# A macaron block on eight cores: the order of feed-forwards and norms, the queues of the first weights, and where zero products stand

## The chip, the cores and the metric

The kernel runs on the eight NeuronCores of one Trainium2 chip. Each core works on one sequence of 512 tokens of 128 features with its own copy of all weights, and no core waits for another. The metric is the device time in microseconds (us) of the slowest core.

## The reference

The block is x = x + 0.5·FFN(norm(x)), then x = x + Attention(norm(x)), then x = x + 0.5·FFN(norm(x)) with the same feed-forward weights, all in float32:

```python
def ffn(x):                       # weights are int8 values in int32, scale 1/127
    h = silu(x @ wg.T) * (x @ wu.T)      # 128 -> 384
    return h @ wd.T                      # 384 -> 128
def attention(x):                 # 16 heads of 64; its own norm with gamma, beta comes first
    q, k, v = split(norm(x) * gamma + beta @ w_qkv.T)
    sim = causal(q * 64**-0.5 @ k.T)
    return softmax(sim) @ v @ w_out.T + b_out
```

## The kernel before

Each engine has an instruction list written out by hand; the order of the calls in the source is the order of the engine, and semaphores tie the engines together. The 512 tokens are two chunks of 256 (CHUNKS, CT), each of two tiles of 128.

**First feed-forward.** SP issues all loads on one DMA queue: the two chunks of x, the three thirds of the feed-forward weights (gate, up, down: load_ffn), gamma and beta, then the attention weights. DVE (VectorE) does bn_stats, bn_aggr and the variance of a chunk (norm), GpSimd (POOL) the power of -0.5 (factors), DVE the scaling (normed). TensorE (PE) transposes the chunk (ffn_input), ScalarE (ACT) copies it rounded (input_hi), DVE takes the remainder (input_lo), and gate_up multiplies both halves with gate and up, for one of three hidden tiles at a time. ACT applies SiLU (silu), DVE multiplies by the up half (hidden), PE multiplies by the down weights (down), DVE adds to x (ffn_add). ACT also rounds the int weights (weights_hi) and the four blocks of query and key weights (qk_weights_hi); POOL takes their remainders (qk_weights_lo).

**Attention.** PE transposes a normed chunk (attn_input), ACT applies gamma and beta, PE makes the first head pair's queries and keys in float32 (early_products), ACT and DVE copy them (early_queries, early_keys), and DVE splits the input into a rounded part and a remainder (attn_split), which every later projection needs. The first of those is the split product, three matmuls each for query and key; here it stands right after scores(1). The steps of attention (scores, maxima, exponentials, recips, normalise, transpose_probs, pair_values, pair_outputs) follow in rounds of two steps, in a fixed order on each engine.

**Second feed-forward.** add_late adds the last head pair's output of chunk 1 and then of chunk 0; the norm, transposes and feed-forward follow with chunk 1 as a (the first) and chunk 0 as b. The last ffn_add releases the last store.

warm(n, bank) is n bfloat16 products of a zero tile with 512 zero columns, whose result nobody reads.

## Time and profile before

| | us |
|---|---|
| median of 3 runs | 125.26 (124.92 to 126.05) |
| profiled execution, whole | 126.11 |
| its span, slowest core (core 3) | 124.3 |
| spans of the eight cores | 121.5 to 124.3 |
| PE busy in the span | 111.8 (90%) |
| DVE, ACT, POOL busy | 75.3, 71.1, 46.8 |

The span goes from the first to the last instruction of a core; the profiled execution's time is 1.8 us above its span. Timelines give start and length of each operation; a matmul row's length holds the time until its result has landed, so neighbouring rows overlap. A float32 matmul is recorded as two instructions.

### The profile page before, as it was taken

To read this page: it belongs to the slowest core of one execution; us is meant where nothing else is said; L and a number is where in the kernel's file an instruction comes from. 1 tells how busy PE (TensorE), PEld (TensorE's weight loads), DVE (VectorE), ACT (ScalarE), POOL (GpSimd) and SP (SyncE) were. 2 spreads that over 40 slices of the span, in tenths; PEclk is the share of its full clock that TensorE was granted. 3 is DMA by queue.
4 is the path that set the end of the run, shared out by engine and by line. 5 is a ranking of instruction groups with operands and counts; after the bars stand their busy time and mean duration, and the time that the engine had idled before them with its cause. 6 is when DMAs were issued, how large, how long until landed. Compare 5 with 4: busy or idle time off the path is not lost.

```text
span 124.3 us, 2461 instructions; the slowest of 8 cores (121.5 to 124.3 us)
## 1 busy us (share of the span) xinstructions
PE 111.8 (90%) x852; PEld 80.9 (65%) x852; DVE 75.3 (61%) x263; ACT 71.1 (57%) x206; POOL 46.8 (38%) x87
## 2 busy tenths in 40 slices
PE   5979668999999999999999999999999988936991
PEld 2349536555737597885669697566868677824990
DVE  0735584687696936629892763987393771248541
ACT  4083954195858892872978195388646393442330
POOL 3523650169195680260349035045707035022000
PEclk9999996899999999999999999999999999999599
DMA  2899500000000000000000000000000000000002
GB/s 86 184 226 256 237 3 0 0 8 0 0 3 0 5 3 0 0 5 0 0 0 0 5 0 0 3 0 8 0 0 0 0 5 0 0 0 0 5 0 84
DMA packets 2316, 3.50 MB, mean 28 GB/s; under 512 B 384, under 2 KB 1408, under 8 KB 2304
## 3 DMA queue, kind: packets, MB, share of 16 engines
q1 hardware_dynamic: 2304, 3.34, 9.6%
q8 instruction: 7, 0.11, 0.4%
q14 instruction: 5, 0.04, 0.1%
HBM read 3.08 MB, written 0.26 MB: 27 GB/s over the span
## 4 chain that ended last, share of the span: by engine, by line
PE 57%; ACT 14%; DVE 13%; DMA 7%; SPq 3%; issue 2%; POOL 1%; ACTq 0%; DVEq 0%
PE bank L758 13%; PE bank L615 11%; PE bank L714 10%; ACT prob L353 8%; DMA wqk<-w_qk 7%; PE bank L781 6%; ACT pt L361 4%; PE bank L653 3%; PE bank L693 3%; DVE bank L517 3%; PE bank L690 3%; PE bank L609 2%; PE bank L611 2%; PE bank L610 2%; DVE bnst L435 2%
## 5 line engine op out<-in xcount | busy, mean ns | idle before, releaser
L275 POOL TENSOR_SCALAR prob<-prob,rrec 128x128 f32<-128x128 f32 (+2 forms) x64 | 32.9, 532 | 43.4 <-DVE rrec L523 43.1
L353 ACT ACTIVATE prob<-bank,negm 128x128 f32<-128x128 f32 (+2 forms) x64 | 33.3, 535 | 19.0 <-DVE negm L517 17.3
L517 DVE CUSTOM_DVE_ANT_0 bank<-bank,mask 128x128 f32<-128x128 f32 (+2 forms) x64 | 29.3, 518 | 0.0
L529 DVE COPY pt<-bank 128x384 f32<-128x384 f32 (+1 forms) x24 | 14.4, 600 | 17.7 <-PE bank L615 17.7
L615 PE MATMUL bank<-ident,prob 128*128 128x128 f32 x160 | 22.0, 276 | 1.1 <-ACT pt L361 1.1
L714 PE MATMUL bank<-k,q 64*128 64x128 f32 (+3 forms) x128 | 21.6, 456 | 0.4
L615 PEld LDWEIGHTS bank<-ident,prob 128*128 128x128 f32 x160 | 18.0, 141 | 4.3 <-ACT pt L361 1.6
L758 PEld LDWEIGHTS bank<-pt,v 128*64 128x64 f32 x288 | 16.1, 137 | 5.1 <-issue 3.1
L758 PE MATMUL bank<-pt,v 128*64 128x128 f32 (+1 forms) x288 | 19.2, 287 | 0.0
L361 ACT ACTIVATE pt<-bank 128x384 f32<-128x384 f32 (+1 forms) x24 | 12.9, 536 | 7.0 <-PE bank L615 7.0
L714 PEld LDWEIGHTS bank<-k,q 64*128 64x128 f32 x128 | 9.7, 186 | 8.5 <-issue 3.4
L353 ACT ACTIVATION_READ_ACCUMULATOR prob<-bank,negm 128x1 f32 x64 | 13.6, 212 | 0.0
L523 DVE RECIPROCAL rrec<-rsum 128x2 f32<-128x2 f32 (+1 forms) x24 | 4.0, 168 | 9.4 <-ACT prob L353 9.4
L781 PE MATMUL bank<-wo,o 128*128 128x128 f32 x64 | 8.9, 282 | 0.2 <-ACT o L375 0.2
L653 PE MATMUL bank<-wdown,h_f 128*128 128x128 f32 x48 | 8.0, 318 | 1.1 <-DVE h_f L471 1.1
L517 DVE DVE_READ_ACCUMULATOR2_ANT negm<- 128x1 f32 x64 | 8.9, 140 | 0.0
L781 PEld LDWEIGHTS bank<-wo,o 128*128 128x128 f32 x64 | 7.9, 191 | 1.5 <-ACT o L375 1.2
L471 DVE TENSOR_TENSOR h_f<-h_f,bank 128x256 f32<-128x256 f32 x12 | 5.0, 421 | 6.5 <-ACT h_f L312 6.2
L241 POOL TENSOR_TENSOR rstd<-vareps,minus_half 128x2 f32<-128x2 f32 x6 | 4.2, 701 | 12.3 <-DVE vareps L446 12.2
L653 PEld LDWEIGHTS bank<-wdown,h_f 128*128 128x128 f32 x48 | 7.3, 226 | 1.6 <-DVE h_f L471 1.5
L620 PE MATMUL bank<-zero_bf 128*128 128x512 bf16 x18 | 6.6, 524 | 1.3 <-POOL zero_bf L233 1.3
L609 PE MATMUL bank<-xa_lo,wqk_hi 128*128 128x512 f32 x14 | 7.4, 528 | 0.3
(70 smaller groups left out, 129.4 us busy)
## 6 DMA issues: line engine op xcount, KB each, us to landing
wqk<-w_qk SPq DMA_DIRECT2D x4, 256.0 KB, 8.3
wffn_i<-w_ffn SPq DMA_DIRECT2D x3, 192.0 KB, 5.0
wv<-w_v SPq DMA_DIRECT2D x2, 256.0 KB, 7.7
wo<-w_o SPq DMA_DIRECT2D x1, 512.0 KB, 6.8
xres<-x SPq DMA_DIRECT2D x2, 128.0 KB, 2.7
out<-xres SPq DMA_DIRECT2D x2, 128.0 KB, 1.7
bout<-b_out SPq DMA_DIRECT2D x1, 128.0 KB, 8.4
vec<-vectors SPq DMA_DIRECT2D x1, 1.0 KB, 4.8
```

What stands on the lines that cost most here:

```text
L275: last = pool.tensor_scalar(cols, cols, stat(rrec, s, i, h), 1.0, ALU.mult, ALU.mult)
L353: last = act.activation(prob[h][:, s % PROBS, cols], b_s[s % 2][h][:, cols], ACT.Exp, bias=stat(negm, s, i, h), scale=-1.0, accum_out=stat ...
L361: act.activation(pt[0][:, s % PTS, 0:cols_of(s)], b_t[0][:, 0:cols_of(s)], ACT.Copy).then_inc(pt_ready[0], 1)
L517: last = dve.tensor_tensor_reduce(tile, tile, mask[:, SEQ - P * (q + 1):], scale=-1.0, scalar=-MASKED, op0=ALU.add, op1=ALU.min, accum_out ...
L529: dve.tensor_copy(pt[1][:, s % PTS, 0:cols_of(s)], b_t[1][:, 0:cols_of(s)]).then_inc(pt_ready[1], 1)
L609: pe.matmul(dst, lhs[0], rhs[1], start=start, stop=False)
L615: last = pe.transpose(dst[:, t * P:(t + 1) * P], src[:, t * P:(t + 1) * P], ident[:, :])
L620: pe.matmul(into[:, :], zero_bf[:, 0:P], zero_bf[:, :], start=True, stop=True)
L653: last = pe.matmul(b_c[f][c][:, CT + t * P:CT + (t + 1) * P], h_f[:, i, t * P:(t + 1) * P], wdown[:, j * P:(j + 1) * P], start=(j, t) == ( ...
L714: last = pe.matmul(b_s[s % 2][h][:, block_cols(s, i)], q_sb[n % 2][half(h), q * P:(q + 1) * P], k_sb[n % 2][half(h), 0:(q + 1) * P], start ...
L758: last = pe.matmul(into[half(h), dst], v_sb[:, g, kt, head * DH:(head + 1) * DH], pt[h][:, s % PTS, src], start=start and kt == 0, stop=st ...
L781: last = pe.matmul(into[:, t * P:(t + 1) * P], o_sb[n % 2][:, q * P:(q + 1) * P], wo[:, n, :], start=start and t == 0, stop=stop and t == ...
```

## The change

**Loads.** ACT issues gate and up on its own DMA queue as its first two instructions; SP keeps down. Gate is rounded by ACT, up by DVE, down by ACT after input_hi(0), each with a semaphore of its own. **First feed-forward.** PE does the rounded products of two hidden tiles before their remainders, and all of chunk 0's gate and up ahead of chunk 1's transposes. On ACT the blocks 0, 1 and 2 of query and key weights move behind SiLUs, block 3 and the value weights into attention; on DVE ffn_add and norm of chunk 0 stand before the last two hidden products of chunk 1, and normed(a) before ffn_add(1); on POOL the two factors pass two weight remainders. **Attention's start.** The two chunks are done one after the other: products and scores(0) of chunk 0, then chunk 1; the transposes go to banks of their own (b_a). Sixteen tiny transposes and three zero products go; two, three, one and three zero products come. **Second feed-forward.** Ten zero products before its first transposes and two behind them; add_late(0) and stats of chunk 0 go ahead of normed(a); chunk b's transposes, gate and up interleave with chunk a's down products, and ffn_add(a) stands before hidden(b, 1).

The core of the diff:

```diff
@@ -212,8 +210,8 @@
 
             for c in range(CHUNKS):
                 load_x(c)
-            for i in range(3):
-                load_ffn(i)
+            cols = slice(2 * HID, 3 * HID)
+            sp.dma_start(wffn_i[:, cols], wffn_d[:, cols]).then_inc(ffn_loaded[2], 16)
             sp.dma_start(vec[:, :], vec_d).then_inc(vectors_loaded, 16)
             load_qk(0)
             load_v(0)
...
-            for i in range(3):
-                qk_weights_lo(i)
+            qk_weights_lo(0)
             for c in range(CHUNKS):
                 factors(CHUNKS + c)
+            qk_weights_lo(1)
+            qk_weights_lo(2)
...
+            for i in range(2):
+                cols = slice(i * HID, (i + 1) * HID)
+                act.dma_start(wffn_i[:, cols], wffn_d[:, cols]).then_inc(ffn_loaded[i], 16)
...
-            weights_hi(0)
-            weights_hi(1)
+            gate_weights()
             input_hi(0)
-            weights_hi(2)
-            qk_weights_hi(0)
+            down_weights()
             silu(0, 0)
             input_hi(1)
             silu(0, 1)
             silu(0, 2)
+            qk_weights_hi(0)
+            for j in range(HJ):
+                silu(1, j)
+            load_table(ACT.Exp)
             qk_weights_hi(1)
-            silu(1, 0)
-            silu(1, 1)
             qk_weights_hi(2)
-            silu(1, 2)
-            load_table(ACT.Exp)
-            qk_weights_hi(3)
-            act.wait_ge(v_loaded[1], 16)
...
             act.wait_ge(vectors_loaded, 16)
             attn_input(0)
+            early_queries(0)
             attn_input(1)
-            early_queries(0)
             early_queries(1)
             exponentials(0, 0)
             exponentials(0, 1)
+            qk_weights_hi(3)
             act.wait_ge(early_done, 5)
             act.activation(q_sb[1][:, :], b_x[:, :], ACT.Copy, scale=SM_SCALE).then_inc(early_q_ready, 1)
             exponentials(1, 0)
             exponentials(1, 1)
+            act.wait_ge(v_loaded[1], 16)
+            act.activation(wv_hi[:, :], wv[:, value_cols(1)], ACT.Copy).then_inc(wv_hi_ready, 1)
             act.wait_ge(early_done, 7)
...
-            for m in (CHUNKS, CHUNKS + 1):
-                input_hi(m)
-                for j in range(HJ):
-                    silu(m, j)
+            a, b = CHUNKS, CHUNKS + 1
+            input_hi(a)
+            silu(a, 0)
+            input_hi(b)
+            silu(a, 1)
+            silu(a, 2)
+            for j in range(HJ):
+                silu(b, j)
...
             normed(0)
+            dve.wait_ge(ffn_loaded[1], 16)
+            dve.tensor_copy(wffn[:, HID:], wffn_i[:, HID:2 * HID]).then_inc(up_weights_ready, 1)
             input_lo(0)
             normed(1)
             hidden(0, 0)
             input_lo(1)
             hidden(0, 1)
             hidden(0, 2)
-            for j in range(HJ):
-                hidden(1, j)
+            hidden(1, 0)
             a, b = CHUNKS, CHUNKS + 1
             ffn_add(0)
             dve.wait_ge(ffn_added, 1)
             norm(a, ATTN_EPS)
+            hidden(1, 1)
+            hidden(1, 2)
+            normed(a)
             ffn_add(1)
             dve.wait_ge(ffn_added, 2)
             norm(b, ATTN_EPS)
-            normed(a)
             normed(b)
...
+            early_keys(0)
+            dve.wait_ge(mask_ready, 2)
+            maxima(0, 0)
+            maxima(0, 1)
+            early_keys(1)
             attn_split(0)
-            early_keys(0)
-            early_keys(1)
             attn_split(1)
-            dve.wait_ge(mask_ready, 2)
-            for s in range(2):
-                maxima(s, 0)
-                maxima(s, 1)
+            maxima(1, 0)
+            maxima(1, 1)
...
             norm(a, FFN_EPS)
-            normed(a)
             add_late(0)
             dve.wait_ge(out_added, LAST + 1)
-            norm(b, FFN_EPS)
-            input_lo(CHUNKS)
-            normed(b)
-            for j in range(HJ):
-                hidden(CHUNKS, j)
-            input_lo(CHUNKS + 1)
-            for j in range(HJ):
-                hidden(CHUNKS + 1, j)
-            for m in (CHUNKS, CHUNKS + 1):
-                ffn_add(m)
+            stats(b)
+            normed(a)
+            moments(b)
+            variances(b, FFN_EPS)
+            a, b = CHUNKS, CHUNKS + 1
+            input_lo(a)
+            normed(2 * CHUNKS + 1)
+            hidden(a, 0)
+            input_lo(b)
+            hidden(a, 1)
+            hidden(a, 2)
+            hidden(b, 0)
+            ffn_add(a)
+            hidden(b, 1)
+            hidden(b, 2)
+            ffn_add(b)
...
                 for part in range(2):
+                    if m == 0 and j == 0:
+                        pe.wait_ge((gate_weights_ready, up_weights_ready)[part], 1)
                     pe.matmul(dst[:, part * CT:(part + 1) * CT], ffn_w(part, j), xT_hi[:, c, :], start=part == 0, stop=False)
...
+            def gate_up(m, *js):
+                for j in js:
+                    gate_up_hi(m, j)
+                for j in js:
+                    gate_up_lo(m, j)
...
-            warm(4, b_x)
-            gate_up(0, 0)
+            warm(2, b_x)
+            gate_up(0, 0, 1)
+            gate_up(0, 2)
             ffn_input(1)
-            gate_up(0, 1)
-            gate_up(0, 2)
             down(0, 0)
+            down(0, 1)
             gate_up(1, 0)
-            down(0, 1)
+            down(0, 2)
             gate_up(1, 1)
             gate_up(1, 2)
-            down(0, 2)
             for j in range(HJ):
                 down(1, j)
...
-            warm(3, b_x)
+            warm(2, b_o)
 
             def attn_input(c):
                 pe.wait_ge(normed_ready, CHUNKS + c + 1)
-                transposes(b_c[0][c], xn[:, CHUNKS + c, :], TC).then_inc(xaT_done, 1)
+                transposes(b_a[c], xn[:, CHUNKS + c, :], TC).then_inc(xaT_done, 1)
...
             attn_input(0)
+            warm(3, b_s[1][0])
+            early_products(0)
+            scores(0)
+            warm(1, b_s[1][0])
             attn_input(1)
-            early_products(0)
+            warm(3, b_s[1][0])
             early_products(1)
-            scores(0)
             scores(1)
             pe.wait_ge(wqk_lo_ready, 1)
             pe.wait_ge(xa_lo_ready, CHUNKS)
...
             a, b = CHUNKS, CHUNKS + 1
+            warm(10, bank[3])
             ffn_input(a)
-            for j in range(HJ):
-                gate_up(a, j)
+            warm(2, bank[3])
+            gate_up(a, 0, 1)
             ffn_input(b)
-            for j in range(HJ):
-                down(a, j)
-            for j in range(HJ):
-                gate_up(b, j)
+            gate_up(a, 2)
+            down(a, 0)
+            gate_up(b, 0, 1)
+            down(a, 1)
+            gate_up(b, 2)
+            down(a, 2)
             for j in range(HJ):
                 down(b, j)
```

What the orders show at the three places that the prediction speaks of. VectorE from chunk 0's last hidden products of the first feed-forward to the first scores' maxima (h_f is the hidden tile, L476 or L484 the add to x, L457 or L465 the scaling, L510 or L521 the keys' copy), before:

```order
L471 TENSOR_TENSOR h_f<-h_f,bank 128x256 x5
L476 SCALAR_TENSOR_TENSOR xres<-bank,xres 128x256
L435 BN_STATS bnst<-xres 128x6 x2
L441 BN_AGGR bnmv<-bnst 128x2 x2
L446 TENSOR_SCALAR vareps<-bnmv 128x2
L476 SCALAR_TENSOR_TENSOR xres<-bank,xres 128x256
L435 BN_STATS bnst<-xres 128x6 x2
L441 BN_AGGR bnmv<-bnst 128x2 x2
L446 TENSOR_SCALAR vareps<-bnmv 128x2
L457 TENSOR_SCALAR xn<-xres,bnmv,rstd 128x128 x4
L504 CAST xa_hi<-xa_f 128x256
L506 TENSOR_TENSOR xa_lo<-xa_f,xa_hi 128x256
```

The same stretch in the change:

```order
L484 SCALAR_TENSOR_TENSOR xres<-bank,xres 128x256
L443 BN_STATS bnst<-xres 128x6 x2
L449 BN_AGGR bnmv<-bnst 128x2 x2
L454 TENSOR_SCALAR vareps<-bnmv 128x2
L479 TENSOR_TENSOR h_f<-h_f,bank 128x256 x2
L465 TENSOR_SCALAR xn<-xres,bnmv,rstd 128x128 x2
L484 SCALAR_TENSOR_TENSOR xres<-bank,xres 128x256
L443 BN_STATS bnst<-xres 128x6 x2
L449 BN_AGGR bnmv<-bnst 128x2 x2
L454 TENSOR_SCALAR vareps<-bnmv 128x2
L465 TENSOR_SCALAR xn<-xres,bnmv,rstd 128x128 x2
L521 COPY k<-bank 128x256
```

Chunk 0's add, norm and scaling moved forward; the first keys' copy stands behind chunk 1's scaling, and the split of the input (L504 and L506 before) moved further back. TensorE from the end of the first feed-forward to the split product, before:

```order
L653 MATMUL bank<-wdown,h_f 128x128 x8
L678 MATMUL bank<-ident 128x64 x16
L620 MATMUL bank<-zero_bf 128x512 x3
L615 MATMUL bank<-ident,xn 128x128 x4
L690 MATMUL bank<-xa_f,wqk 128x256 x4
L714 MATMUL bank<-k,q 128x128 x2
L714 MATMUL bank<-k,q 128x256 x2
L714 MATMUL bank<-k,q 128x512 x2
L609 MATMUL bank<-xa_lo,wqk_hi 128x512
```

In the change (zero products are L637, transposes L632, early products L712, scores L736):

```order
L637 MATMUL bank<-zero_bf 128x512 x2
L632 MATMUL bank<-ident,xn 128x128 x2
L637 MATMUL bank<-zero_bf 128x512 x3
L712 MATMUL bank<-xa_f,wqk 128x256 x2
L736 MATMUL bank<-k,q 128x128 x2
L736 MATMUL bank<-k,q 128x256 x2
L637 MATMUL bank<-zero_bf 128x512
L632 MATMUL bank<-ident,xn 128x128 x2
L637 MATMUL bank<-zero_bf 128x512 x3
L712 MATMUL bank<-xa_f,wqk 128x256 x2
L736 MATMUL bank<-k,q 128x512 x2
L626 MATMUL bank<-xa_lo,wqk_hi 128x512
```

Chunk 1's transposes and products moved behind the first step's scores. TensorE in the second feed-forward, in the change (before, each kind of product of a chunk stood in one block, gate and up of b behind all of a's down products):

```order
L637 MATMUL bank<-zero_bf 128x512 x10
L632 MATMUL bank<-ident,xn 128x128 x2
L637 MATMUL bank<-zero_bf 128x512 x2
L656 MATMUL bank<-xT_hi,wffn 128x256 x4
L664 MATMUL bank<-xT_lo,wffn 128x256 x4
L632 MATMUL bank<-ident,xn 128x128 x2
L656 MATMUL bank<-xT_hi,wffn 128x256 x2
L664 MATMUL bank<-xT_lo,wffn 128x256 x2
L680 MATMUL bank<-wdown,h_f 128x128 x2
L656 MATMUL bank<-xT_hi,wffn 128x256 x4
L664 MATMUL bank<-xT_lo,wffn 128x256 x4
L680 MATMUL bank<-wdown,h_f 128x128 x2
```

One of a's three down products now follows its hidden tile at once, and b's gate and up stand among them.

## Rows read from the trace of the kernel before

**Rows 1.** Spans and granted clock by core, one row each

```profile
core 3: 124.3 us, clock 0.973
...
core 5: 121.6 us, clock 0.986
```

**Rows 2.** Timeline of PE, core 5: start us, us, operation, idle before it, releaser

```profile
7.40 0.50 PE L639 MATMUL bank<-xT_hi,wffn 128*128 128x256 f32 x2 [0.39 <-ACT xT_hi L307]
...
8.89 0.40 PE L643 MATMUL bank<-xT_lo,wffn 128*128 128x256 f32 x2
9.12 0.40 PE L639 MATMUL bank<-xT_hi,wffn 128*128 128x256 f32 x2
...
18.48 1.95 PE L690 MATMUL bank<-xa_f,wqk 128*128 128x256 f32 x8
...
22.10 0.50 PE L609 MATMUL bank<-xa_lo,wqk_hi 128*128 128x512 f32 x1
```

**Rows 3.** Timeline of PE, core 3, same stretch

```profile
7.87 0.50 PE L639 MATMUL bank<-xT_hi,wffn 128*128 128x256 f32 x2 [0.62 <-ACT xT_hi L307]
...
14.10 1.78 PE L653 MATMUL bank<-wdown,h_f 128*128 128x128 f32 x12 [1.10 <-DVE h_f L471]
...
19.64 3.50 PE L690 MATMUL bank<-xa_f,wqk 128*128 128x256 f32 x8
...
24.81 0.50 PE L609 MATMUL bank<-xa_lo,wqk_hi 128*128 128x512 f32 x1
```

**Rows 4.** Timeline of ACT, core 3: weights, and one SiLU

```profile
6.61 0.94 ACT L302 ACTIVATE wffn<-wffn_i 128x384 fp32r<-128x384 int32 x2 [4.38 <-DMA wffn_i<-w_ffn]
...
12.69 0.63 ACT L317 ACTIVATE wqk_hi<-wqk 128x512 fp32r<-128x512 f32 x1 [2.04 <-DMA wqk<-w_qk]
...
14.28 0.38 ACT L312 ACTIVATE h_f<-bank 128x256 f32<-128x256 f32 x1
```

**Rows 5.** Timeline of DVE, core 5, first 18 us

```profile
3.04 0.49 DVE L435 BATCH_NORM_STATS2 bnst<-xres 128x6 f32<-128x128 f32 x2 [3.04 <-DMA xres<-x]
...
4.91 0.60 DVE L457 TENSOR_SCALAR xn<-xres,bnmv,rstd 128x128 f32<-128x128 f32 x2
...
13.96 0.42 DVE L476 SCALAR_TENSOR_TENSOR xres<-bank,xres 128x256 f32<-128x256 f32 x1
...
17.55 0.60 DVE L457 TENSOR_SCALAR xn<-xres,bnmv,rstd 128x128 f32<-128x128 f32 x2 [0.33 <-POOL rstd L241]
```

**Rows 6.** Timeline of DVE, core 3, last norm before attention

```profile
18.62 0.60 DVE L457 TENSOR_SCALAR xn<-xres,bnmv,rstd 128x128 f32<-128x128 f32 x2 [0.33 <-POOL rstd L241]
```

**Rows 7.** Timeline of SP's DMA queue, core 3

```profile
0.73 0.86 SPq L201 DMA_DIRECT2D xres<-x  x2
1.63 1.36 SPq L205 DMA_DIRECT2D wffn_i<-w_ffn  x3
```

**Rows 8.** Page, 40 slices of the span: DMA busy share

```profile
DMA  2899500000000000000000000000000000000002
```

**Rows 9.** Timeline of DVE, core 5, end of attention

```profile
106.75 0.42 DVE L545 TENSOR_TENSOR xres<-bank,xres 128x256 f32<-128x256 f32 x1 [2.37 <-PE bank L781]
```

**Rows 10.** Timeline of DVE, core 3, last feed-forward

```profile
109.43 0.42 DVE L545 TENSOR_TENSOR xres<-bank,xres 128x256 f32<-128x256 f32 x1 [2.36 <-PE bank L781]
...
111.68 0.60 DVE L457 TENSOR_SCALAR xn<-xres,bnmv,rstd 128x128 f32<-128x128 f32 x2 [0.82 <-POOL rstd L241]
...
113.45 0.17 DVE L446 TENSOR_SCALAR vareps<-bnmv 128x2 f32<-128x2 f32 x1
...
121.75 0.42 DVE L476 SCALAR_TENSOR_TENSOR xres<-bank,xres 128x256 f32<-128x256 f32 x1 [0.47 <-PE bank L653]
```

**Rows 11.** Timeline of PE, core 3, last feed-forward

```profile
112.34 0.44 PE L615 MATMUL bank<-ident,xn 128*128 128x128 f32 x2 [2.50 <-DVE xn L457]
...
115.93 2.70 PE L653 MATMUL bank<-wdown,h_f 128*128 128x128 f32 x12
...
120.04 1.67 PE L653 MATMUL bank<-wdown,h_f 128*128 128x128 f32 x12
```

More of the change, by code:

```diff
@@ L201, in load_x @@
                 sp.dma_start(chunk(xres, c), chunk(x_d, c)).then_inc(x_loaded[c], 16)
-            def load_ffn(i):
-                cols = slice(i * HID, (i + 1) * HID)
-                sp.dma_start(wffn_i[:, cols], wffn_d[:, cols]).then_inc(ffn_loaded[i], 16)
             def load_qk(i):
@@ L294, in load_table, with gate_weights, down_weights @@
                 act.activation(table[:, :], minus_half[:, 0:1], func)
+            for i in range(2):
+                cols = slice(i * HID, (i + 1) * HID)
+                act.dma_start(wffn_i[:, cols], wffn_d[:, cols]).then_inc(ffn_loaded[i], 16)
             act.wait_ge(constants_ready, 1)
             load_table(ACT.Silu)
-            def weights_hi(i):
-                cols = slice(i * HID, (i + 1) * HID)
-                act.wait_ge(ffn_loaded[i], 16)
-                act.activation(wdown[:, :] if i == 2 else wffn[:, cols], wffn_i[:, cols], ACT.Copy).then_inc(ffn_weights_ready, 1)
+            def gate_weights():
+                act.wait_ge(ffn_loaded[0], 16)
+                act.activation(wffn[:, 0:HID], wffn_i[:, 0:HID], ACT.Copy).then_inc(gate_weights_ready, 1)
+            def down_weights():
+                act.wait_ge(ffn_loaded[2], 16)
+                act.activation(wdown[:, :], wffn_i[:, 2 * HID:], ACT.Copy).then_inc(down_weights_ready, 1)
             def input_hi(m):
@@ L629, in ffn_w, with gate_up_hi @@
                 return wffn[:, cols]
-            def gate_up(m, j):
+            def gate_up_hi(m, j):
                 f, c = m // CHUNKS, chunk_of(m)
@@ L661, in _ @@
             ffn_input(0)
-            warm(4, b_x)
-            gate_up(0, 0)
+            warm(2, b_x)
+            gate_up(0, 0, 1)
+            gate_up(0, 2)
             ffn_input(1)
-            gate_up(0, 1)
-            gate_up(0, 2)
             down(0, 0)
+            down(0, 1)
             gate_up(1, 0)
-            down(0, 1)
+            down(0, 2)
             gate_up(1, 1)
             gate_up(1, 2)
-            down(0, 2)
             for j in range(HJ):
                 down(1, j)
-            for _ in range(8):
-                for h, into in enumerate((b_o, b_x)):
-                    rows = half(h)
-                    pe.transpose(into[:, 0:DH], ident[rows, :], ident[rows, rows])
-            warm(3, b_x)
+            warm(2, b_o)
             def attn_input(c):
                 pe.wait_ge(normed_ready, CHUNKS + c + 1)
-                transposes(b_c[0][c], xn[:, CHUNKS + c, :], TC).then_inc(xaT_done, 1)
+                transposes(b_a[c], xn[:, CHUNKS + c, :], TC).then_inc(xaT_done, 1)
             def early_products(c):
```

13 lines of the change are left out of this document (7 added, 6 removed).

## The prediction

> **What bounds the kernel now.** First the spans by core, since the slowest counts: core 3 takes 124.3 us, core 5 takes 121.6 at a higher mean clock [rows 1]. The reader should ask where the 2.7 us lie. TensorE's timeline of both cores answers: the first split product, the seam between attention's start and its steady part, begins at 22.10 on core 5 and at 24.81 on core 3 [rows 2, 3]; the first add behind attention begins at 106.75 and 109.43 [rows 9, 10]. Both distances are 84.6 us. The steady part is a fixed length, and the 2.7 us are all in front of the seam.
>
> In front of it core 3 loses twice. ACT waits 2.04 us for the second block of query weights, and a SiLU stands behind that copy [rows 4]; TensorE idles 1.10 us before the rest of the down products [rows 3]. And the granted clock falls to its lower level: the early products take 3.50 us on core 3 and 1.95 on core 5 [rows 2, 3]. Behind attention all goes through one chain of norm, transposes and feed-forward, from 109.43 to the last add at 121.75, 12.32 us [rows 10]; TensorE idles 2.50 us ahead of its transposes and then does one set of 12 down products in 2.70 us and the next in 1.67, again the lower clock [rows 11].
>
> **The sum, stage by stage.** I count for an undisturbed core and put the spread between cores on top.
>
> *Start to the first gate product.* It begins at 7.40 on core 5 and 7.87 on core 3 [rows 2, 3], held there by weights: ACT rounds gate and up from 6.61 on core 3 [rows 4], although the normed input ends at 4.91 + 0.60 = 5.51 on core 5 [rows 5]. SP issues x from 0.73 and the weights from 1.63 [rows 7]; on ACT's queue gate leaves 0.9 us earlier. With up rounded on DVE behind normed(0) (a 128x384 copy, which I take as 0.5 like ACT's two in 0.94 [rows 4]), weights stop being last and x becomes last: 5.51 + 0.44 transposes [rows 11] + 0.38 for the rounded copy and hand-overs = 6.45 with x untouched. But the 16 DMA engines have 0.8 to 0.9 of their time busy from the second slice on [rows 8], and now 384 KB of weights share them with the 256 KB of x. Both chunks of x must land before normed(0) in DVE's order. Bounds: x not delayed at all (0), or by the whole transfer of as many bytes, at 3.04 for x now [rows 5] some 1.5 us. I take 0.85, the middle: first gate at **7.3**.
>
> The Trainium skill, "DMA: Bandwidth & Descriptors", section "Issuing engines are not separate DMA queues", says that transfers issued from different engines run on the same 16 engines and interleave, so a second issuer saves only issue time. The busy share of rows 8 agrees that there is no spare rate. By that rule the gate weights gain the issue time and x pays; if x paid nothing the sum would be 0.85 lower.
>
> *First gate to normed(b).* Before: 17.55 - 7.40 = 10.15 on core 5 and 18.62 - 7.87 = 10.75 on core 3 [rows 2, 3, 5, 6]. Now: a pair of products starts each 0.23 (8.89 to 9.12 [rows 2]), so chunk 0's six pairs take 1.4 and chunk 1's transposes are through at 1.9. ACT rounds them and does two SiLUs at 0.38 each, overlapping to about 0.27 apart [rows 4]: 2.85. DVE's multiplies are the size of its add, 0.42 [rows 5]; the last of chunk 0 ends at 3.45. TensorE meanwhile waits about 0.9 for the second of them, then does gate and up of chunk 1 among two down parts (a part is a third of 1.67 less the landing, 0.45 [rows 11]): through at 5.5. Chunk 0's add starts at 5.05 and its norm ends 1.4 later (the add of core 3's tail starts at 109.43, the scaling's power could start at 110.9, 111.68 less the 0.82 idle [rows 10]). The two deferred multiplies and normed(a) follow to 7.9, while POOL's power (within the 0.82 [rows 10]) hides behind the multiplies. Only then ffn_add(1), because it needs down products of those multiplies: 7.85, norm to 9.3, power to 10.1. So normed(b) starts at first gate + **10.1**. Chunk 0 gains about 2 us, chunk 1 hardly anything: its add is 1.5 later after chunk 0's than now, because normed(a) and two multiplies stand between. The wait for the second query block is gone: its copy is behind all SiLUs, at first gate + 7.3 = 14.6, when the block, at 12.69 now [rows 4], has long landed. The cover is ACT's idle time; were it gone, ACT's copy of xa for chunk 0 at +8.4 would be next to be late.
>
> *normed(b) to the split product.* Before 22.10 - 17.55 = 4.55 on core 5 and 24.81 - 18.62 = 6.19 on core 3 [rows 2, 3, 5, 6]; the difference of 1.64 is the clock. Now the first keys' copy waits in DVE behind normed(b), although chunk 0's products were ready 0.5 before. Then in series: normed(b) 0.6, keys 0.4, scores(0) 0.75, a zero product 0.2, transposes 0.45, xa 0.55, two products 0.95 (half of 1.95 [rows 2]) with 0.2 to land, keys 0.4, and two splits of 0.7 each: with hand-overs **5.95**. scores(0) and scores(1) together are what is left of 4.55. So an undisturbed core pays 1.4 here, a core with the clock fallen gains 0.2. The zero products themselves cost nothing: they stand in waits for ACT and DVE of 0.6 to 0.9.
>
> The seam is therefore at 7.3 + 10.1 + 5.95 = 23.35, 1.25 *later* than on core 5 and 1.5 earlier than on core 3. The first gate product differs by 0.47 between the two cores now [rows 2, 3], so I put 0.4 on the slowest: 23.75.
>
> *Seam to the first add:* 84.6, unchanged. TensorE runs on without a wait from the seam; ACT has 1.1 us more in there (block 3 and the value weights), but its first exponentials start 1.6 before they do relative to the seam now. Cover gone, that 1.1 would be the price.
>
> *Tail.* From the first add (0). DVE's norm ends at 1.45 and the power at 2.25; add_late(0) and stats(b) fit between, so normed(a) stays at 2.25 (111.68 - 109.43 [rows 10]). moments and variances of b end at 3.2, against 113.45 + 0.17 - 109.43 = 4.2 now [rows 10]. The ten zero products, 2.2 us at the upper clock, lie in the 2.50 us idle [rows 11]. Gate at 3.8, chunk b's transposes at 4.8, gate and up of a through at 5.7, the first down part as soon as its hidden tile is there; b's gate and up with two of a's down parts end at 8.4, a's add at 8.7, b's last two multiplies at 9.8, one down part and its landing: the last add at **10.5**. Saved: 12.32 - 10.5 = 1.8, of which 1.0 is the clock (2.70 less 1.67 [rows 11]) and the rest b's gate and up, which no longer wait for a's down products. From the last add to the end of the span stays 124.3 - 121.75 = 2.55 [rows 1, 10].
>
> **The number.** 23.75 + 84.6 + 10.5 + 2.55 = 121.4, against 124.3. The profiled execution's whole time, 126.11, is 1.8 above its span: 123.2. The median of the runs shown, 125.26, is 0.85 below the profiled execution, so the comparison with it is -2.1 us, 1.6%.
>
> **Rivals.**
> - *x is not delayed* (chance 0.13). For it: the early slices of DMA are not full, 0.2 in the first [rows 8]. Then 123.2 - 0.85 = 122.4.
> - *x is delayed by the full 1.5 or more, or the down weights hold up the first SiLU* (0.10). ACT has the down weights' copy ahead of silu(0, 0), and they are third in line as bytes go. About 1.1 more: 124.3.
> - *The clock falls once all the same* (0.17). TensorE still idles 0.9 in the first feed-forward, 1.1 before the second down part and 1.1 before scores(0). At the start that costs 1.64: 124.8; in the tail 1.2: 124.4. Against it: core 5 kept the clock through its start [rows 2], which has fewer products around its waits.
> - *The tail gives back only the clock* (0.05), because ffn_add(a) holds b's multiplies in DVE longer than I count: 1.0 instead of 1.8, 124.0.
> - *Slower* (0.07). The clock is down from the early products through scores(1), which is now a longer series of short pieces, for twice what core 3 loses, and again in the tail: 3.3 + 1.2, 127.7. It decides against the change from a loss of 3.3 us, that is if at least two such pieces fall together on one core.
> - The forecast, within 0.7 of 123.2, has the remaining 0.48.
>
> A time differs from no change from about 1% on, 1.25 us: faster is under 124.0, slower over 126.5. Faster: 0.48 and 0.13, and some of the cases near 124.0, together 0.70. Same: 0.23. Slower: 0.07. The range that leaves out the last rival and the best tenth: 121.9 to 124.9.
>
> **What would show it.** Right: every core's seam between 22.9 and 23.9, with less spread than now; 84.6 behind it; the last add 10.5 behind the first; no early product row near 0.4 us per instruction; DVE idle before its first stats longer than 3.04. Wrong: a seam at 22 (x not delayed, or chunk 1 not serial as I count), TensorE rows at the lower clock, or a distance in the steady part other than 84.6, which would mean that ACT or POOL, and not TensorE's order, sets it.

## The result, and the profile after

The change takes 129.86 us (median of 4 runs, 129.11 to 130.4), the kernel before, in 4 runs beside it, 125.49: a ratio of 1.031 with the interval [1.0258, 1.0363]. It is slower by 3%, and the forecast of 123.2 us and its range, 121.9 to 124.9, both missed. The profiled execution of the change is the one of 129.11 us, 1.8 above its longest span, as in the kernel before. In some executions of several of these kernels a few cores run long at a much lower clock (the kernel before then takes 136.75 us, beside a median of 124.98); the medians below keep such executions and the ratios leave them out.

The spans by core of the change, three of the eight:

```profile
core 4: 125.2 us, clock 0.986
core 5: 124.6 us, clock 1.000
...
core 7: 127.3 us, clock 0.973
```

Core 5 never leaves the upper clock and is still 3.0 us longer than core 5 before [rows 1]. So the clock cannot be the whole story. Next the stages, cut at the marks that the prediction uses. The first row and the marks are starts read from the timelines, the other rows their differences, in us; "S" is the first split product:

| | before, core 5 | before, core 3 | change, core 5 | change, core 7 |
|---|---|---|---|---|
| first gate product | 7.40 | 7.87 | 8.04 | 8.51 |
| from there to normed(b) | 10.15 | 10.75 | 10.40 | 11.51 |
| normed(b) to S | 4.55 | 6.19 | 8.15 | 9.30 |
| S to the first add | 84.65 | 84.62 | 84.59 | 84.61 |
| first to last add | 12.24 | 12.32 | 10.82 | 10.82 |
| last add to the end | 2.6 | 2.55 | 2.6 | 2.55 |

One stage carries the loss: normed(b) to S, 3.6 us longer on core 5 at the same upper clock. On all eight cores the steady part is 84.54 to 84.61 and the last feed-forward 10.80 to 10.82; from normed(b) to S two cores (0 and 5) take 8.15 and the other six 9.30 to 9.55.

DVE's timeline of the change on core 7 (start us, us, operation, idle before it, releaser) shows the stage's head:

```profile
4.07 0.49 DVE L443 BATCH_NORM_STATS2 bnst<-xres 128x6 f32<-128x128 f32 x2 [4.07 <-DMA xres<-x]
...
6.01 0.49 DVE L443 BATCH_NORM_STATS2 bnst<-xres 128x6 f32<-128x128 f32 x2 [0.96 <-DMA xres<-x]
...
17.00 0.61 DVE L465 TENSOR_SCALAR xn<-xres,bnmv,rstd 128x128 f32<-128x128 f32 x2
...
20.02 2.49 DVE L465 TENSOR_SCALAR xn<-xres,bnmv,rstd 128x128 f32<-128x128 f32 x2 [0.81 <-POOL rstd L239]
22.43 0.41 DVE L521 COPY k<-bank 128x256 f32<-128x256 f32 x1
...
113.93 0.42 DVE L556 TENSOR_TENSOR xres<-bank,xres 128x256 f32<-128x256 f32 x1 [2.36 <-PE bank L803]
...
124.75 0.42 DVE L484 SCALAR_TENSOR_TENSOR xres<-bank,xres 128x256 f32<-128x256 f32 x1 [0.92 <-PE bank L680]
```

normed(a) takes 0.61 at 17.00; normed(b), the same two instructions on the same shapes, takes **2.49** at 20.02. It is no wait for data: the row starts when the power is there, and the time lies in the instructions themselves. It is 2.49 on all eight cores, and 0.60 before [rows 5, 6]. POOL's timeline of the same core and stretch shows what runs beside it:

```profile
19.29 0.69 POOL L239 TENSOR_TENSOR rstd<-vareps,minus_half 128x2 f32<-128x2 f32 x1 [2.32 <-DVE vareps L454]
19.94 2.48 POOL L244 TENSOR_TENSOR wqk_lo<-wqk,wqk_hi 128x512 fp32r<-128x512 f32 x2
```

POOL goes straight on from the power into the remainders of weight blocks 1 and 2, from 19.94 to 22.42, and DVE's scalings end with them, at 22.51. TensorE's timeline of the change on core 7 shows who waits:

```profile
7.63 0.41 PE L632 MATMUL bank<-ident,xn 128*128 128x128 f32 x2 [1.70 <-DVE xn L465]
...
8.51 0.90 PE L656 MATMUL bank<-xT_hi,wffn 128*128 128x256 f32 x4
...
19.11 1.13 PE L712 MATMUL bank<-xa_f,wqk 128*128 128x256 f32 x4
22.98 1.65 PE L736 MATMUL bank<-k,q 64*128 64x128 f32 x8 [2.75 <-DVE k L521]
...
29.32 0.47 PE L626 MATMUL bank<-xa_lo,wqk_hi 128*128 128x512 f32 x1 [0.19 <-DVE xa_lo L517]
...
114.18 2.32 PE L637 MATMUL bank<-zero_bf 128*128 128x512 bf16 x10
116.84 0.44 PE L632 MATMUL bank<-ident,xn 128*128 128x128 f32 x2 [0.34 <-DVE xn L465]
```

and the same place on core 5:

```profile
21.41 0.93 PE L736 MATMUL bank<-k,q 64*128 64x128 f32 x8 [2.74 <-DVE k L521]
...
26.59 0.47 PE L626 MATMUL bank<-xa_lo,wqk_hi 128*128 128x512 f32 x1 [0.20 <-DVE xa_lo L517]
```

The first keys' copy is queued behind normed(b) in DVE, so TensorE idles 2.75 us ahead of scores(0). The eight score products take 0.93 on core 5, at 2.4 GHz, and 1.65 on core 7, at 1.2. Three windows of core 7 tell the clock by stretch:

```profile
core 7: us, PE busy (x) PEld busy (x) DVE busy (x) ACT busy (x) POOL busy (x), PEclk, DMA share, GB/s
9.00:12.00 3.00, 3.00 (x17) 3.00 (x15) 0.85 (x4) 0.81 (x3) 0.00 (x0) 0.50 0.88 189
23.00:26.00 3.00, 3.00 (x13) 1.79 (x14) 1.21 (x7) 0.36 (x1) 0.00 (x0) 0.50 0.00 0
119.00:122.00 3.00, 3.00 (x26) 2.80 (x25) 1.93 (x5) 1.75 (x6) 0.00 (x0) 1.00 0.02 5
```

The granted clock is at half in the first gate products (behind 1.70 us of idling for x) and again behind the wait for the keys. In the last feed-forward it stays full, with the zero products in the wait, where before the first set of down products ran at half [rows 11].

My theory from this: **DVE's scalings cannot run beside POOL's remainders**, which costs 1.9 us directly and, through the longer wait of TensorE, the clock on most cores. The rivals: the second DMA queue that delays x; the longer chain of the new order; the clock alone, with the 2.49 only a symptom.

### The profile page after: what moved, and what is told of

Its sections match the earlier page's. It is cut to its first block, busy times and chain, and to the rows that moved or that the text cites. A ratio compares the mean times of both kernels' runs of the same rounds, so it can differ in the third digit from the quotient of the medians.

```text
span 127.3 us, 2461 instructions; the slowest of 8 cores (124.6 to 127.3 us)
## 1 busy us (share of the span) xinstructions
PE 114.1 (90%) x852; PEld 81.0 (64%) x852; DVE 77.4 (61%) x264; ACT 70.5 (55%) x205; POOL 46.7 (37%) x87
## 3 DMA queue, kind: packets, MB, share of 16 engines
HBM read 3.08 MB, written 0.26 MB: 26 GB/s over the span
## 4 chain that ended last, share of the span: by engine, by line
PE 58%; DVE 17%; ACT 13%; issue 4%; DMA 4%; POOL 1%; SPq 0%; ACTq 0%; DVEq 0%; POOLq 0%
PE bank L780 13%; PE bank L632 11%; PE bank L736 9%; ACT prob L354 8%; PE bank L803 6%; DMA xres<-x 4%; ACT pt L362 3%; PE bank L715 3%; DVE bank L528 3%; DVE xn L465 3%; PE bank L680 3%; PE bank L656 3%; PE bank L664 2%; PE bank L626 2%; PE bank L628 2%
## 5 line engine op out<-in xcount | busy, mean ns | idle before, releaser
L736 PE MATMUL bank<-k,q 64*128 64x128 f32 (+3 forms) x128 | 22.6, 470 | 3.7 <-DVE k L521 3.4
L632 PE MATMUL bank<-ident,prob 128*128 128x128 f32 x160 | 22.0, 276 | 1.1 <-ACT pt L362 1.1
L632 PEld LDWEIGHTS bank<-ident,prob 128*128 128x128 f32 x160 | 18.0, 141 | 4.3 <-ACT pt L362 1.6
L736 PEld LDWEIGHTS bank<-k,q 64*128 64x128 f32 x128 | 10.1, 194 | 12.0 <-issue 6.4
L637 PE MATMUL bank<-zero_bf 128*128 128x512 bf16 x34 | 11.2, 468 | 1.3 <-POOL zero_bf L231 1.3
L680 PEld LDWEIGHTS bank<-wdown,h_f 128*128 128x128 f32 x48 | 6.5, 203 | 2.4 <-DVE h_f L479 2.4
L637 PEld LDWEIGHTS bank<-zero_bf 128*128 128x128 bf16 x34 | 3.9, 118 | 5.9 <-issue 3.4
```

Source lines behind the costliest of these rows:

```text
L632: last = pe.transpose(dst[:, t * P:(t + 1) * P], src[:, t * P:(t + 1) * P], ident[:, :])
L637: pe.matmul(into[:, :], zero_bf[:, 0:P], zero_bf[:, :], start=True, stop=True)
L680: last = pe.matmul(b_c[f][c][:, CT + t * P:CT + (t + 1) * P], h_f[:, i, t * P:(t + 1) * P], wdown[:, j * P:(j + 1) * P], start=(j, t) == ( ...
L736: last = pe.matmul(b_s[s % 2][h][:, block_cols(s, i)], q_sb[n % 2][half(h), q * P:(q + 1) * P], k_sb[n % 2][half(h), 0:(q + 1) * P], start ...
```

## Experiments on POOL's remainders

**e1**: the change, with blocks 1 and 2 held back until normed(b) is through. The semaphore is there already, and nothing else is altered.

```diff
                 factors(CHUNKS + c)
+            pool.wait_ge(normed_ready, 2 * CHUNKS)
             qk_weights_lo(1)
             qk_weights_lo(2)
```

> The changed kernel with one wait more: POOL's remainders of weight blocks 1 and 2 start only when normed(b) is done. In the change normed(b), two scalings of 128x128 that take 0.34 us each in the kernel before, takes 1.3 us each, as long as one POOL remainder (1.27), and both remainders run beside it. Theory A (the two engines exclude each other here, and DVE waits): normed(b) falls from 2.49 to 0.60 us, TensorE's idle time before scores(0) from 2.75 to about 0.9, the seam (first split product) is 1.9 us earlier on every core, or a little more where the clock fell in the gap, and the time is 2 us shorter, about 127.8. Theory B (the late x and the half-speed products in front cause both): normed(b) stays above 2 us and the time within 0.7 of the change's 129.9.

Measured: 126.32 us, ratio 1.0039 [0.9995, 1.0083], no difference from the kernel before. One wait on POOL gives 3.5 us back, more than the 1.9 of the scalings and the 2 that was expected. DVE, core 5:

```profile
18.36 0.60 DVE L466 TENSOR_SCALAR xn<-xres,bnmv,rstd 128x128 f32<-128x128 f32 x2 [0.81 <-POOL rstd L239]
18.88 0.42 DVE L522 COPY k<-bank 128x256 f32<-128x256 f32 x1
```

POOL, same core and stretch:

```profile
19.04 2.49 POOL L244 TENSOR_TENSOR wqk_lo<-wqk,wqk_hi 128x512 fp32r<-128x512 f32 x2 [0.72 <-DVE xn L466]
```

and TensorE:

```profile
19.44 0.93 PE L737 MATMUL bank<-k,q 64*128 64x128 f32 x8 [0.86 <-DVE k L522]
```

normed(b) is back at 0.60, TensorE's wait is 0.86 instead of 2.74, and normed(b) to S is 6.26 or 6.27 on *every* core. That is 1.89 less than on the change's cores at the upper clock (8.15), exactly the 2.49 less 0.60, and 3.0 to 3.3 less than on its other six. So the held-up scalings and the clock share the loss, and in this stage the clock fell because of the wait that they cause: in e1 it falls there on no core. POOL's two remainders take 2.49 in either place: POOL pays nothing, DVE pays all. What is left, 6.26 against the 4.55 of before, is the price of doing the chunks one after the other at the full clock, 1.7 us; the tail gives 1.5 of it back.

**e2**: the other way round, the kernel before with the change's order on POOL only.

```diff
-            for i in range(3):
-                qk_weights_lo(i)
+            qk_weights_lo(0)
             for c in range(CHUNKS):
                 factors(CHUNKS + c)
+            qk_weights_lo(1)
+            qk_weights_lo(2)
```

> The kernel before with nothing changed but POOL's order, as in the change: remainder 0, both factors, remainders 1 and 2. Theory A (exclusion): the remainders now run beside the scalings of the norm before attention; normed(b) grows from 0.60 to about 2.5 us, the seam moves back by 1.9 us and, since TensorE idles longer there, the clock falls on most cores: 2 to 3.5 us slower than before, 127.5 to 129. Theory B: POOL's order is hidden, no difference above 0.3 us.

Measured: 132.52 us for the profiled execution, outside the 127.5 to 129 that was expected; the other three took 139.00 to 140.21, so there is no ratio. Spans are 125.8 to 130.7. DVE, core 5:

```profile
17.97 2.49 DVE L458 TENSOR_SCALAR xn<-xres,bnmv,rstd 128x128 f32<-128x128 f32 x2 [0.33 <-POOL rstd L241]
```

POOL:

```profile
17.90 2.47 POOL L246 TENSOR_TENSOR wqk_lo<-wqk,wqk_hi 128x512 fp32r<-128x512 f32 x2
```

and TensorE:

```profile
20.51 0.69 PE L616 MATMUL bank<-ident,xn 128*128 128x128 f32 x2 [2.39 <-DVE xn L458]
21.00 3.62 PE L691 MATMUL bank<-xa_f,wqk 128*128 128x256 f32 x8
```

The 2.49 appears in the old kernel as well, with one DMA queue and the old order of chunks. normed(b) to S grows from 4.55 to between 7.99 and 9.2 on all cores: 1.9 for the scalings and 1.5 or more for the clock, as in the early products' 3.62 against 1.95 [rows 2]. The whole time is no price of this edit: core 0, the slowest, also had ACT wait 3.08 us for query weights, and on all cores the last feed-forward takes 12.94 to 13.30 where seven of eight took 12.24 to 12.32 before, the clock being down there for longer, for a reason that stays open.

**e11**: the dose, with one remainder beside normed(b) and the wait behind it.

```diff
             qk_weights_lo(1)
+            pool.wait_ge(normed_ready, 2 * CHUNKS)
             qk_weights_lo(2)
```

> The changed kernel with one of the two POOL remainders left beside normed(b) and the other behind it. Exclusion theory: each of the two scalings waits for one POOL operation, so now only the first is long: 1.3 and 0.34 us, normed(b) 1.55 in all, and the seam 0.95 earlier than in the change relative to normed(b). If the length came from something else than the POOL operations, it stays at 2.49.

Measured: 127.1 us in one run, with no interval, between e1 and the change. DVE, core 5:

```profile
17.76 1.53 DVE L466 TENSOR_SCALAR xn<-xres,bnmv,rstd 128x128 f32<-128x128 f32 x2 [0.81 <-POOL rstd L239]
```

POOL:

```profile
17.69 1.26 POOL L244 TENSOR_TENSOR wqk_lo<-wqk,wqk_hi 128x512 fp32r<-128x512 f32 x1
19.37 1.26 POOL L244 TENSOR_TENSOR wqk_lo<-wqk,wqk_hi 128x512 fp32r<-128x512 f32 x1 [0.42 <-DVE xn L466]
```

One remainder costs the scalings 0.93 (1.53 less 0.60), two cost 1.89. One scaling that meets one POOL instruction ends with it, and the other keeps its length: the cost goes by the number of POOL's instructions that meet DVE's, and TensorE's stage follows: 7.18 on the five cores that kept the clock in it, against 6.26 and 8.15. The clock falls on the three others.

## Experiments on the DMA queues

**e4**: the kernel before with gate and up issued by ACT, down by SP, as in the change.

```diff
-            for i in range(3):
-                load_ffn(i)
+            load_ffn(2)
...
+            for i in range(2):
+                cols = slice(i * HID, (i + 1) * HID)
+                act.dma_start(wffn_i[:, cols], wffn_d[:, cols]).then_inc(ffn_loaded[i], 16)
```

> The kernel before with gate and up issued by ACT as in the change, all else as before (ACT still rounds both). Theory: x lands later, first stats at 3.5 to 4.1 us instead of 2.9 to 3.4 and the second chunk's stats up to 2 us after the first's instead of 0.88; the weights land sooner; the first gate product comes within 0.5 us of where it was (6.5 to 8.45), so the time changes by less than 0.7 us. Rival (the queues are the whole loss in front): first gate 1 us later on most cores and at least 1 us slower. Second rival (the forecast's hope): gate product 0.5 us earlier and the time 0.5 us shorter.

Measured: 125.88 us, ratio 0.9976 [0.9932, 1.002]. x's first chunk is there at 3.33 to 4.57 on the eight cores (before 2.94 to 3.41) and its second up to 2.1 us later (before 0.88), but in the kernel before the first gate product waits for the weights, and most of the delay of x lies in that slack: it starts at 7.07 to 9.34, in the mean of the cores at 8.06 against 7.65.

**e12 and e5**: the change, and e1, with all three loads on SP again.

```diff
-            cols = slice(2 * HID, 3 * HID)
-            sp.dma_start(wffn_i[:, cols], wffn_d[:, cols]).then_inc(ffn_loaded[2], 16)
+            for i in range(3):
+                cols = slice(i * HID, (i + 1) * HID)
+                sp.dma_start(wffn_i[:, cols], wffn_d[:, cols]).then_inc(ffn_loaded[i], 16)
...
-            for i in range(2):
-                cols = slice(i * HID, (i + 1) * HID)
-                act.dma_start(wffn_i[:, cols], wffn_d[:, cols]).then_inc(ffn_loaded[i], 16)
```

> The changed kernel with only its loads undone: SP issues x, gate, up and down on one queue. x is back at 0.88 between its chunks, the first gate product at 6.5 to 7.1; normed(b) is still 2.49 us and the clock still falls before scores(0). The slowest core loses 1.5 to 2.5 us of its seam: time 127.8 against the change's 129.9. If the two queues cost nothing beside the exclusion, it stays above 129.

> The changed kernel with remainders 1 and 2 behind normed(b), as in the first experiment, and all three thirds of the feed-forward weights issued by SP behind x, as before. Theory A (x lands late because gate and up share the DMA engines with it): second chunk's stats are back at 0.88 us behind the first's and no later than 4.3 (3.8 to 6.6 with two queues), no core does its first gate products at the lower clock, and the slowest core's seam is 1 to 2 us earlier: spans of the slowest core about 123.7 instead of 125.5, time about 124.8. Theory B (the two queues pay): the first gate product comes later on every core, 7.6 to 8.5, since weights are last again, and the time is 126.3 or more.

Measured: e12 takes 128.05 us, ratio 1.0247 [1.0178, 1.0316], an interval that overlaps the change's; e5 takes 124.10, ratio 0.9929 [0.9877, 0.9981], clear of e1's. DVE of e5, core 3, first stats of both chunks:

```profile
3.01 0.49 DVE L441 BATCH_NORM_STATS2 bnst<-xres 128x6 f32<-128x128 f32 x2 [3.01 <-DMA xres<-x]
...
3.89 0.48 DVE L441 BATCH_NORM_STATS2 bnst<-xres 128x6 f32<-128x128 f32 x2
```

On one queue both chunks are there by 3.89, without a wait between them, where the change had 4.07 and 6.01 on core 7. The first gate product starts at 6.46 to 7.11 on the eight cores of e5 and 6.36 to 7.11 of e12, against 7.38 to 8.63 in the change. So on one queue the first gate product is, in the mean of the cores, 0.8 us earlier than before (6.88 in e5 against 7.65), by up's rounding on DVE and the new order of ACT's copies together, which no run separates; the second queue takes more than that back (8.0 in the mean), about 1% between e5 and e1. In e12 normed(b) is 2.49 on all cores and the stage behind it 8.15 to 10.51: the queue was never the cause of the large loss.

## Experiments on the last feed-forward

**e3**: the kernel before with the whole second feed-forward of the change. **e7**: the same without the zero products. **e8**: the kernel before with the zero products alone, in its old order:

```diff
             a, b = CHUNKS, CHUNKS + 1
+            warm(10, bank[3])
             ffn_input(a)
+            warm(2, bank[3])
             for j in range(HJ):
                 gate_up(a, j)
```

> The kernel before up to the end of attention, then the change's second feed-forward on ACT, DVE and PE with its twelve zero products. Theory: seam as before (22.1 to 24.8), 84.6 us behind it, and first add to last add 10.8 us as in the change instead of 12.3: 1.5 us faster, 123.9, and 1.3 to 2.5 by core. Rival: the tail's gain in the change came from something the new start brought along (less load on the other cores at that time, another phase of the clock); then the tail stays near 12 and the time near 125.3.

> The kernel before with the change's second feed-forward but without its twelve zero products. Theory (clock and order both count): TensorE's rows fall to the lower clock for part of the tail, first add to last add about 11.8 us, between 10.8 with the zero products and 12.3 before. If the order alone brought it, 10.8 on all cores; if the zero products alone, 12.3.

> The kernel before with nothing but the twelve zero products of the second feed-forward (ten before its first transposes, two behind them). Theory: the clock stays up, down products of chunk a take 1.7 instead of 2.1 to 2.7 us, first add to last add about 11.3 us. If the order is what counts, 12.3.

Measured: e3 123.84 us, ratio 0.9824 [0.9715, 0.9932]; e7 125.84 in two runs, 1.0101 [0.9782, 1.042], an interval that holds 1; e8 123.43, 0.9855 [0.9785, 0.9926]. The last feed-forward, first to last add: e3 10.79 to 10.81 on all cores, e8 10.77 to 10.79 on all cores. e7 10.79 and 10.80 on the two cores whose clock stayed full, 11.93 to 12.09 on five, 13.35 on one. e7's whole time does not measure the tail: on its slowest core, core 0, normed(b) comes 13.8 us behind the first gate product, 2.8 us later than on any core before. TensorE of e8, core 0:

```profile
107.47 2.10 PE L620 MATMUL bank<-zero_bf 128*128 128x512 bf16 x9
109.92 0.44 PE L615 MATMUL bank<-ident,xn 128*128 128x128 f32 x2 [0.34 <-DVE xn L457]
...
113.10 1.59 PE L653 MATMUL bank<-wdown,h_f 128*128 128x128 f32 x12
...
116.09 1.66 PE L653 MATMUL bank<-wdown,h_f 128*128 128x128 f32 x12
```

TensorE of e7, core 3, the new order without them:

```profile
109.85 0.44 PE L624 MATMUL bank<-ident,xn 128*128 128x128 f32 x2 [2.50 <-DVE xn L461]
...
113.58 1.20 PE L648 MATMUL bank<-xT_hi,wffn 128*128 128x256 f32 x4
```

The first set of down products takes 1.59 in e8 and 2.70 before [rows 11]: with zero products in the idle stretch the clock does not fall. In e7 TensorE idles 2.50 us and four gate products later take 1.20. The change's gain of 1.5 us in the tail is the clock: at the full clock the old and the new order take the same 10.8, so interleaving the chunks gave it nothing, where I had counted 0.8 (and had expected 11.3 of e8). Where the clock does fall, the new order may save a little: 11.93 to 12.09 on five cores of e7, 12.24 to 12.32 on seven before.

## A version that beats both

**e6**: the kernel before with the new tail, SiLUs of chunk 1 ahead of ACT's weight copies (block 3 and the value weights go into attention), and blocks 1 and 2 on POOL held until normed(b) is through. **e9**: e6, with the remainders moved on (block 1 behind both splits of the input, 2 and 3 into the steady part, the bias ahead of them), up rounded on DVE, and eleven zero products at attention's start in place of sixteen tiny transposes and three zero products. **e10**: e9 with these sixteen and three back in their place. The core of e9 against e6 on POOL:

```diff
-            pool.wait_ge(normed_ready, 2 * CHUNKS)
-            qk_weights_lo(1)
-            qk_weights_lo(2)
...
-            pool.wait_ge(bias_loaded, 16)
-            for c in range(CHUNKS):
-                add_bias(c)
+            qk_weights_lo(1)
...
-                    qk_weights_lo(3)
+                    pool.wait_ge(bias_loaded, 16)
+                    for c in range(CHUNKS):
+                        add_bias(c)
+                if r in (2, 3):
+                    qk_weights_lo(r)
```

> The kernel before with the change's second feed-forward, and with the weight blocks moved as in the change on ACT (block 0 behind silu(0, 2), 1 and 2 behind the table load, 3 and the value weights into attention) and POOL's remainders 1 and 2 behind normed(b); chunk order before attention, DVE's order and the one DMA queue as before. Expected: no SiLU waits for a weight block, so normed(b) starts 9.4 us behind the first gate product on every core, as now on cores 0, 4 and 7 of the kernel before (the others 10.2 to 11.1); 4.55 to the seam, 84.6, tail 10.8. Time 1 us below the kernel with the new tail alone, 122.8. Rival: ACT's copies of blocks 1 and 2 now end behind the transposes of chunk 0 and hold up xa; then 4.55 grows to 5 or more and nothing is won.

> The kernel of the sixth experiment with three more edits: POOL's remainder 1 waits until the input is split, 2 and 3 move into attention rounds 2 and 3 and the bias into round 0; up is rounded by DVE behind normed(0), as in the change; and before attention nine zero products take the place of the sixteen tiny transposes and three, with two more between the chunks' transposes. Exclusion theory: in the sixth experiment POOL's remainders ran beside the split (its cast took 1.24 instead of 0.28 us, its subtraction 1.37 instead of 0.42); with POOL out of the way normed(b) to seam is 4.55 and the steady part 84.6 again. Rounding on two engines brings the first gate product to 6.5 to 7.1 as in the fifth. So the seam is at 20.5 to 21.5, the slowest span 119.5, time 121.3, 3.5% faster than before. Rival (the early stages are bound by weights that arrive later for a faster start): seam at 22, time 122.8.

> The ninth kernel with the sixteen tiny transposes and three zero products before attention, as before, in place of the eleven zero products. If the zero products there are what keeps the clock, one to three cores do their early products at the lower clock (3.5 instead of 1.95 us), their seam is 1.6 us later and the time 0.5 to 1.5 us above the ninth's. If the shorter idle time alone is enough, there is no difference.

Measured: e6 123.56 us, ratio 0.9892 [0.9681, 1.0103], no difference from before that the interval shows. normed(b) is 0.60, but S comes 5.70 behind it and not 4.55. DVE of e6, core 0:

```profile
17.84 1.24 DVE L509 CAST xa_hi<-xa_f 128x256 fp32r<-128x256 f32 x1 [0.26 <-ACT xa_f L338]
19.10 1.37 DVE L511 TENSOR_TENSOR xa_lo<-xa_f,xa_hi 128x256 fp32r<-128x256 f32 x1
20.40 0.74 DVE L515 COPY k<-bank 128x256 f32<-128x256 f32 x2
21.06 0.28 DVE L509 CAST xa_hi<-xa_f 128x256 fp32r<-128x256 f32 x1
```

POOL of e6, core 0:

```profile
17.65 2.54 POOL L246 TENSOR_TENSOR wqk_lo<-wqk,wqk_hi 128x512 fp32r<-128x512 f32 x2 [0.71 <-DVE xn L462]
```

I had only moved the collision: now the first chunk's split meets the remainders. Its cast takes 1.24 (the second chunk's, with POOL free, 0.28) and its subtraction 1.37.

e9: 121.78 us, ratio **0.9731 [0.9681, 0.9782]**. DVE of e9, core 1:

```profile
17.51 0.29 DVE L509 CAST xa_hi<-xa_f 128x256 fp32r<-128x256 f32 x1 [0.26 <-ACT xa_f L336]
17.84 0.43 DVE L511 TENSOR_TENSOR xa_lo<-xa_f,xa_hi 128x256 fp32r<-128x256 f32 x1
```

normed(b) to S is 4.55 on all cores, S at 20.2 to 21.2 instead of 22.07 to 24.81, the tail 10.8. Where the remainders now meet DVE's work in the steady part, no DVE row is longer than elsewhere. The steady part is 85.0 instead of 84.6, in e6 and e10 too. The traces show where these 0.4 us arise. ACT of e6, core 5:

```profile
24.13 0.64 ACT L319 ACTIVATE wqk_hi<-wqk 128x512 fp32r<-128x512 f32 x1
...
25.12 0.70 ACT L351 ACTIVATE prob<-bank,negm 128x512 f32<-128x512 f32 x1
```

TensorE of e6, core 5:

```profile
25.69 1.97 PE L734 MATMUL bank<-k,q 64*128 64x384 f32 x12
```

and of the kernel before, core 5:

```profile
25.42 1.57 PE L714 MATMUL bank<-k,q 64*128 64x384 f32 x12
```

ACT rounds weight block 3 between the exponentials of two steps, the second step's come 0.5 later, and the scores that wait for them take 1.97 instead of 1.57; everything behind is 0.4 later. The change has the same order on ACT and does not pay, since its first exponentials start 2.0 ahead of S (24.55 against 26.59 on core 5) and those of before and of e6 0.1 behind it. No run moves that copy alone.

e10: 121.58 us, 0.9713 [0.9656, 0.977], no different from e9; the early products are 1.95 on all cores with the tiny transposes too.

## Why the prediction was wrong, by its own steps

The slowest core is 3.0 us longer than before (127.3 against 124.3) where the sum had 2.9 less: 5.9 us of error. For core 7, by the terms of the sum, 0.8 + 1.4 + 3.35 + 0.3:

- **First gate product**: 7.7 for the slowest core, measured 8.51: +0.8. The mechanism was right (x last, weights no longer), the term of 0.85 for x too small. The first chunk came at 4.07, about as the 3.04 and 0.85 say; the second, which normed(0) also waits for, at 6.01. On cores 4 and 6, where it came at 4.7 to 4.8, the product starts at 7.4 to 7.5. By the Trainium skill, "DMA: Bandwidth & Descriptors", section "Issuing engines are not separate DMA queues", transfers of two issuers run on the same DMA engines and interleave, so that the second issuer saves only issue time; x's later landing with two queues (second chunk at 6.01 on core 7 of the change) and earlier with one (3.89 on core 3 of e5) agrees.
- **First gate to normed(b)**: 10.1, measured 10.40 on the six cores that kept the clock: the chain was mis-sized by 0.3. On cores 0 and 7 it is 11.4 to 11.5: +1.1, the clock at half in the gate products behind the wait for x. The rival "the clock falls once" priced one fall at the start; this was the first of two on core 7.
- **normed(b) to S**: 5.95, measured 9.30. This is the step that failed. It took normed(b) at 0.60, the row of before, in a place where POOL does other work: +1.89, shown by e1, e2 and e11. The rest is 0.31 of chain (6.26 in e1) and 1.15 of clock. The prediction spoke of POOL's power only and gave the remainders that the change moves behind it no term at all, neither their own time nor what they do to DVE. The waits "of 0.6 to 0.9" that it counted on are those of e1 (0.86); in the change the one ahead of scores(0) is 2.75.
- **Steady part**: 84.6, measured 84.61. Right.
- **Tail**: 10.5, measured 10.82. The 1.0 us for the clock was too small (1.5, e8), and the 0.8 for the new order was none (e7's two cores, e8).

The slower rival had the direction right and a time of 127.7, by the clock down at the start and in the tail. The tail never lost it, and at the start it was the consequence: at the full clock throughout, core 5 was 3.0 longer than before. I had given it 0.07 because I asked of each moved piece only whether its own engine had time for it, and never what it would do to the engine beside it.

With both faults taken out (e5) the sum is nearly as forecast: S at 23.4 to 23.9 on seven cores (24.79 on the other), 10.8 in the tail, 124.10 us. Even so the old order of chunks with the zero products in the tail (e8, 123.43) is at least as good, and e9 and e10 are better: in the change's order normed(b) comes 10.4 behind the first gate product, in theirs 8.8 to 9.6.

## What to carry to other kernels

When a change moves work on one engine, list for each moved instruction what the other engines do at that time in the new order, above all DVE's scalings, casts and two-operand work in SBUF beside GpSimd's; a duration from a trace holds only for the neighbours it had there. Where a row's duration has grown without a wait, look at the other engine over the same microseconds, and test it by moving that work away. To find what a fix for the clock is worth, put zero products into the idle stretch of the old order before you reorder anything: here two lines gave the whole gain of the tail, 1.5%.

## What the runs showed of the hardware

- **GpSimd's subtractions in SBUF hold up some of DVE's instructions and not others.** Beside POOL's 128x512 subtractions of 1.26 us, DVE's pair of 128x128 scalings took 1.53 (one of them) or 2.49 (two) instead of 0.60, a 128x256 cast 1.24 instead of 0.28, a 128x256 subtraction of two SBUF operands 1.37 instead of 0.43. POOL's own two took 2.47 to 2.55 throughout. Three kinds of instruction paid nothing in the same position. In the kernel before, core 5, a remainder of POOL runs from 13.39 to 14.66:

```profile
13.39 1.27 POOL L246 TENSOR_TENSOR wqk_lo<-wqk,wqk_hi 128x512 fp32r<-128x512 f32 x1 [1.00 <-ACT wqk_hi L317]
```

and DVE, same core, meets it with a multiply and an add that take one operand from PSUM (the add is the 13.96 of [rows 5]) and with the statistics, which read SBUF alone:

```profile
13.62 0.42 DVE L471 TENSOR_TENSOR h_f<-h_f,bank 128x256 f32<-128x256 f32 x1 [0.37 <-ACT h_f L312]
...
14.41 0.49 DVE L435 BATCH_NORM_STATS2 bnst<-xres 128x6 f32<-128x128 f32 x2
```

All three have their usual length. The Trainium skill, "SBUF — State Buffer", section "Who interferes with whom", says that one pair of ports is shared by the two engines as an exclusive lock: an instruction of DVE in a two-port mode, which copies, casts and scalings can enter, and one of GpSimd block each other in full, as do one of DVE with two inputs in SBUF and one of GpSimd that reads SBUF; whoever comes second waits, and a DVE instruction with at most one SBUF input outside those modes does not contend. The rows agree for the scalings, the cast and the subtraction, and for the three that paid nothing. POOL was there first in every one of them, so what DVE does to POOL when it comes first no run here shows, nor the two-port mode itself.
- **The clock after a wait.** Behind idle stretches of 1.70, 2.50 and 2.75 us TensorE's granted clock was at half in the stage that followed; the 2.74 on core 5 was followed by a full clock. Ahead of scores(0) the clock fell in or behind a wait of 2.75 on six of eight cores in the change, of 1.78 on three of eight in e11, and of 0.86 on none in e1. Zero products in the stretch kept the clock through the last feed-forward on all eight cores in the change, e3 and e8.
